# Forming the rank products of four chunks on GpSimd instead of VectorE

## The chip, the cores and the metric

One Trainium2 chip, all 8 of its cores. Each core works on one image of the batch and exchanges nothing with the others. The metric is the device time of the slowest core, in microseconds. On a core five engines run beside each other and meet at semaphores alone: TensorE (PE), VectorE (DVE), ScalarE (ACT), GpSimd (POOL) and SyncE (SP), which here only issues transfers.

## What is computed

The input `x` is f32, 8 x 256 x 64 x 64 (batch, channels, height, width). Cut to what matters:

```python
x = x + conv3x3_mean(ln_c(x))            # ln over the 256 channels, each channel's 3x3 mean
t = to_tokens(x)                         # 4096 tokens of 256
n = ln_t(t)                              # the token normalised over its 256
a = argmax(n[16:32] > 0.5); b = argmax(n[48:64] > 0.5); c = argmax(n[32:48] > 0.5)
m_add = n[0] > .5 and n[1] > .5;  m_sub = n[0] > .5 and not n[1] > .5 and n[2] > .5
# two small nets (add, sub) of three layers of 80, at two positions, on (a, b), (c, c) and n[65], n[66]
y = net_add if m_add else net_sub if m_sub else ...
out = n;  out[64:80] += 2 * onehot(round(y.result at 0));  out[72:88] += ...;  out[80] += carry
x = from_tokens(t + out)
```

Each argmax over 16 marks is a "first mark that is set": the kernel multiplies the 16 marks (0 or 1) by the ranks 16, 15, ... 1 and takes the largest.

## The kernel before

A core holds its image as `x1` with 128 partitions (two columns of 64 rows) and 32 slots of 256 channels. Slots are taken in three staggers: five A_CHUNKS for the first normalisation, 16 groups of two slots for the convolution (PE, by band matrices), and five B_CHUNKS (slots 0 to 6, 6 to 14, 14 to 22, 22 to 28, 28 to 32; below "chunk 0" to "chunk 4") for everything on tokens. The order of the instructions on each engine is written out by hand, and a semaphore counts each step. An engine works strictly in its order, so an instruction that waits holds all behind it.

For the tokens of one chunk `b` the work goes through four engines:

- DVE, from the statistics of the convolved slots: `out_threshold` and `out_gain` (the second of its two instructions, L529, raises `fin_ready`), `marks` (L535: `g`, the 64 marks of each token, raises `g_ready`), `ranks` (L544: `gw`, the product of the last 48 marks with the rank table `rankb`, raises `gw_ready`) and `first_marks` (L550: `top`, the largest of each 16, raises `top_ready`). `gw` is one buffer for all chunks. In chunk 4 `marks` stands behind `out_gain`, elsewhere ahead of it.
- POOL: `operators` (some ten small instructions from L319 on: `ut`, `val`, `u`, `msk` ...; it waits for `fin_ready` first, and its third instruction, L323, raises `u_read`), then `features` (L352 to L362: `hit`, `val`, `feat`; it waits for `top_ready` and raises `feat_ready`). POOL also carries a part of the split of the normalised slots into two f16 parts, `low` (L271), which DVE does for other slots, and the results of chunks 0 and 3.
- PE: `features_in` (L1083, transposes of `feat`, waits for `feat_ready`), `layer1` (L1098), `layer2` (L1109), `layer2_rest` (L1119), `layer3` (L1129 and L1135), between the convolutions (L1061 to L1069), whose inputs the `low` parts are.
- ACT: `features_out` (L901, copies the transposed features to `featT` for `layer1`), `hidden1` and `hidden2` (L910, L917, L924), `norm` (L877), the square roots, and `scale_out` (L893), which scales `x1` in place and so waits for `u_read`: POOL must have read its columns.

The stretches of the written order that matter here are, on DVE, `marks(1), out_gain(1), ranks(1), in_gain(4), in_shift(4), add_convolution(8), x1_statistics(7), low(v, 2), first_marks(1)` (L683 to L691) and `marks(2), out_gain(2), ranks(2), token_major(0), add_convolution(12), low(v, 4), first_marks(2)` (L704 to L710). On POOL it is `norm(24), operators(1), features(1), low(3), operators(2), features(2), operators(3), features(3), operators(4), features(4), result(0), result(3)` (L829 to L840). On ACT it is `scale_out(9), hidden1(1, 2), hidden1(1, 3), hidden2(1, 0), scale_out(3), out_root_of(3), hidden2(1, 1), hidden2_rest(1), scale_out(6), features_out(2)` (L986 to L995), and on PE `convolve(10), layer2(0, 3), convolve(11), features_in(1), layer3(0), layer1(1, 0)` (L1161 to L1166).

Of the kernel before, what the change touches and what calls it, by code (L numbers as in the profile page):

```python
# [8 lines left out]
ALU = mybir.AluOpType  # L9
# [9 lines left out]
P = 2 * H  # L19
# [6 lines left out]
B_CHUNKS = ((0, 6), (6, 14), (14, 22), (22, 28), (28, 32))  # L26
# [17 lines left out]
ALU_LO, AX_LO, OP_COL, OUT_LO, OUT_HI, CARRY = 16, 48, 65, 64, 72, 80  # L44
NIB = 16
GC = AX_LO + NIB
# [55 lines left out]
def piece_of(slot):  # L102
    return next(i for i, (lo, hi) in enumerate(PIECES) if lo <= slot < hi)


def chunk_of(slot):
    return next(a for a, (lo, hi) in enumerate(A_CHUNKS) if lo <= slot < hi)
# [11 lines left out]
def build(nc, x_d, weights_d, cst_d, halves_d, band_d, bandf_d, out_d):  # L119
    with ExitStack() as ctx:  # L120
        def sb(name, shape, dt):
            return ctx.enter_context(nc.sbuf_tensor(name, shape, dt))

        def sem(name):
            return ctx.enter_context(nc.semaphore(name))
# [11 lines left out]
        rankb = halves[:, P // 2:(P + 3 * NIB) // 2].bitcast(BF16)  # L137
# [24 lines left out]
        g = sb("g", [P, SLOTS, GC], BF16)  # L162
        gw = sb("gw", [P, B_MAX, 3 * NIB], BF16)
# [34 lines left out]
        halves_loaded = sem("halves_loaded")  # L198
# [21 lines left out]
        g_ready = sem("g_ready")  # L220
        gw_ready = sem("gw_ready")
        top_ready = sem("top_ready")
# [18 lines left out]
        def over(ap, shape):  # L241
            return ap.broadcast_to(shape)
# [6 lines left out]
        def wait_split_normalised(eng, i):  # L249
            lo, hi = SPLITS[i]  # L250
            for p in sorted({piece_of(j) for j in range(lo, hi)}):
                wait_normalised(eng, p)

        def norm(eng, j):

            eng.wait_ge(norm_ready, chunk_of(j) + 1)
            eng.tensor_scalar(xn[:, j, :], x1[:, j, :], norm_gain[:, j:j + 1], norm_shift[:, j:j + 1], ALU.mult,
                              ALU.add).then_inc(n_ready[piece_of(j)], 1)
# [6 lines left out]
        def low(eng, i):  # L265

            lo, hi = SPLITS[i]
            own = slice(lo - SPLIT_LO, hi - SPLIT_LO)
            wait_split_normalised(eng, i)
            eng.wait_ge(hi_ready[i], 1)  # L270
            eng.tensor_tensor(nlo[:, own, :], xn[:, lo:hi, :], nhi[:, own, :], ALU.subtract).then_inc(lo_ready[i], 1)  # L271
# [37 lines left out]
        def operators(eng, fc, b):  # L309

            lo, hi = B_CHUNKS[b]
            n = hi - lo
            mean, r = out_stat[:, lo:hi, 1:2], rstd[:, lo:hi].unsqueeze(2)
            two = [P, n, 2]
            eng.wait_ge(fin_ready, b + 1)
            if b:

                eng.wait_ge(feat_ready, b)
            fc.count(eng.tensor_tensor(ut[:, 0:n, :], x1[:, lo:hi, OP_COL:OP_COL + 2], over(mean, two), ALU.subtract))  # L319
            fc.wait()  # L320
            parts = [val[:, lo:hi, 2 * j:2 * j + 2] for j in range(PARTS)]
            fc.count(eng.tensor_tensor(parts[0], ut[:, 0:n, :], over(r, two), ALU.mult))
            eng.tensor_tensor(u[:, 0:n, :], ut[:, 0:n, :], over(r, two), ALU.mult).then_inc(u_read, 1)  # L323

            eng.wait_ge(g_ready, b + 1)
            four = [P, n, 2, 2]
            mark, kinds = g[:, lo:hi, 0:1].unsqueeze(3), g[:, lo:hi, 1:3].unsqueeze(3)
            fc.count(eng.tensor_tensor(msk[:, lo:hi, :].rearrange("p w (k d) -> p w k d", k=2), over(mark, four),
                                       over(kinds, four), ALU.mult))
            eng.wait_ge(u_read, b + 1)  # L330
            fc.wait()
            add, sub = msk[:, lo:hi, 0:2], msk[:, lo:hi, 2:4]
            fc.count(eng.tensor_tensor(xres[:, 0:n, :], u[:, 0:n, :], parts[0], ALU.subtract))
            fc.count(eng.tensor_tensor(parts[1], u[:, 0:n, :], parts[0], ALU.subtract))
            fc.count(eng.tensor_tensor(both[:, 0:n, :], add, sub, ALU.mult))
            fc.wait()
            fc.count(eng.tensor_tensor(parts[2], xres[:, 0:n, :], parts[1], ALU.subtract))
            fc.count(eng.tensor_tensor(sub, sub, both[:, 0:n, :], ALU.subtract))
            fc.wait()
            fc.count(eng.tensor_tensor(active[:, lo:hi], msk[:, lo:hi, 0], msk[:, lo:hi, 2], ALU.add))  # L340

        def features(eng, fc, b):

            lo, hi = B_CHUNKS[b]
            n = hi - lo
            two = [P, n, 2]
            if b == 0:
                eng.wait_ge(feat_zeroed, 2)
                eng.wait_ge(ones_set, 1)
            eng.wait_ge(top_ready, b + 1)  # L350
            rank = top[:, lo:hi, :]
            fc.count(eng.tensor_scalar(hit16[:, 0:n, :], rank, 1.0, float(NIB), ALU.min, ALU.mult))  # L352
            fc.wait()
            eng.tensor_tensor(val[:, lo:hi, V_LO:V_LO + 2], hit16[:, 0:n, 0:3:2], rank[:, :, 0:3:2], ALU.subtract)
            fc.count(eng.tensor_tensor(val[:, lo:hi, V_HI:V_HI + 2], over(hit16[:, 0:n, 1:2], two),
                                       over(rank[:, :, 1:2], two), ALU.subtract))
            fc.wait()
            shape = [P, n, PARTS, NV]
            by_part = feat[:, lo:hi, :].rearrange("p w (j r) -> p w j r", r=QUAD)
            for m in range(PIPES):  # L360
                mask = msk[:, lo:hi, 2 * m:2 * m + 1].unsqueeze(3)
                ins = eng.tensor_tensor(by_part[:, :, 0:PARTS, m * NV:(m + 1) * NV],  # L362
                                        over(val[:, lo:hi, :].unsqueeze(2), shape), over(mask, shape), ALU.mult)
                if m == 0:
                    fc.count(ins)
            ins.then_inc(feat_ready, 1)
# [51 lines left out]
        def _(v):  # L418
# [32 lines left out]
            def x1_statistics(gr):  # L451
                v.wait_ge(x1_done, gr + 1)
                out_st.count(v.bn_stats(out_stat[:, gr * GROUP:(gr + 1) * GROUP, :].rearrange("p w n -> p (w n)"),  # L453
                                        x1[:, gr * GROUP:(gr + 1) * GROUP, :].rearrange("p w c -> p c w")))
                out_stats_by[gr] = out_st.n
# [31 lines left out]
            def in_gain(a):  # L487
                cols = slice(*A_CHUNKS[a])
                after("in_deviation", a)
                v.reciprocal(norm_gain[:, cols], in_sd[:, cols]).then_inc(in_gain_ready, 1)  # L490
# [34 lines left out]
            def out_gain(b):  # L525
                cols = slice(*B_CHUNKS[b])
                after("out_rstd", b)
                ln.count(v.tensor_scalar(gain[:, cols], rstd[:, cols], 1.0, None, ALU.add))
                v.scalar_tensor_tensor(shift[:, cols], out_stat[:, cols, 1], -1.0, rstd[:, cols], ALU.mult,  # L529
                                       ALU.mult).then_inc(fin_ready, 1)  # L530
# [8 lines left out]
            def ranks(b):  # L539
                lo, hi = B_CHUNKS[b]  # L540
                if b == 0:
                    v.wait_ge(halves_loaded, 16)
                v.wait_ge(g_ready, b + 1)
                v.tensor_tensor(gw[:, 0:hi - lo, :], g[:, lo:hi, ALU_LO:GC],  # L544
                                over(rankb[:, :].unsqueeze(1), [P, hi - lo, 3 * NIB]), ALU.mult).then_inc(gw_ready, 1)
# [7 lines left out]
            def token_major(b):  # L553

                lo, hi = B_CHUNKS[b]
                v.wait_ge(l3_done, b + 1)
                v.transpose(yt[:, lo * QUAD:hi * QUAD], ps[:, BANK_Y, 0:(hi - lo) * QUAD]).then_inc(y_read, 1)  # L557
# [124 lines left out]
            in_deviation(4)  # L682
            marks(1)  # L683
            out_gain(1)
            ranks(1)
            in_gain(4)
            in_shift(4)
            add_convolution(8)
# [14 lines left out]
            out_threshold(2)  # L703
            marks(2)  # L704
            out_gain(2)
            ranks(2)
            token_major(0)
            add_convolution(12)
            low(v, 4)
# [8 lines left out]
            out_threshold(3)  # L718
            marks(3)
            out_gain(3)  # L720
            ranks(3)
            x1_statistics(14)
            scale_out(v, 7)
            add_convolution(15)
# [9 lines left out]
            out_gain(4)  # L734
            marks(4)
            chosen(1)
            ranks(4)
            first_marks(4)
            digits(1)
            result(1)  # L740
# [12 lines left out]
        def _(pool):  # L753
            fc = Chain(pool, feat_steps)


            def weights_rest():
                pool.wait_ge(w1_first_ready, 1)
# [68 lines left out]
            features(pool, fc, 0)  # L827
            low(pool, 1)
            norm(pool, 24)  # L829
            operators(pool, fc, 1)  # L830
            features(pool, fc, 1)
            low(pool, 3)
            operators(pool, fc, 2)
            features(pool, fc, 2)
            operators(pool, fc, 3)
            features(pool, fc, 3)
            operators(pool, fc, 4)
            features(pool, fc, 4)
            result(0)
# [466 lines left out]
```

## Time and profile before

| | |
|---|---|
| time, median of 2 runs | 80.11 us (79.99 to 80.23) |
| the profiled execution | 80.23 us |
| its span on the slowest core (7) | 78.3 us |
| spans of the 8 cores | 76.7 to 78.3 us |
| busy: PE, ACT, DVE, POOL | 68.8, 58.8, 55.8, 40.9 us |

The profile is that of one execution. Its span runs from the first to the last instruction of a core; the rest of the time lies around it. Starts are in us from the span's start. Consecutive instructions of one engine overlap a little in the rows, since each is shown with its pipeline.

### The profile page before, as it was taken

The page shows a single profiled execution, that of the slowest core. Times are in us where ns is not written, and L with a number is a line of the kernel's source. Part 1 is how long each engine was busy: PE and PEld are TensorE (multiplying, and loading weights), DVE is VectorE, ACT ScalarE, POOL GpSimd, SP SyncE. Part 2 cuts the span into 40 slices and gives each one's busy share as a digit, 9 for nine tenths or more (in the row PEclk, how much of TensorE's full clock was granted, in tenths as well). Part 3 has the DMA queues.
Part 4 walks back from the last instruction along what each step waited for, and adds up shares of the span by engine and source line. Part 5 has one row for each costly group of instructions (what it writes and reads, how often), then busy time and mean ns, then how long its engine had stood idle before and what let it go on. Part 6 is the DMA issues. An engine that isn't in the chain of part 4 may idle for free.

```text
span 78.3 us, 1393 instructions; the slowest of 8 cores (76.7 to 78.3 us)
## 1 busy us (share of the span) xinstructions
PE 68.8 (88%) x388; PEld 27.7 (35%) x388; DVE 55.8 (71%) x171; ACT 58.8 (75%) x123; POOL 40.9 (52%) x117
## 2 busy tenths in 40 slices
PE   3999995999979994999999999999999999999100
PEld 1334442211222213333365332545434553657000
DVE  1025557999999999999999997965998058310650
ACT  6100119991994999999999999989999999988200
POOL 7300000030993889349892787376267879068700
PEclk9999999999999999999999999999999999999955
DMA  0989999997000000000000000000717545897284
GB/s 7 214 178 255 282 329 316 345 298 288 1 0 4 0 0 0 0 0 8 4 4 0 0 0 8 0 0 0 235 33 201 170 141 166 230 290 217 85 247 141
DMA packets 9943, 9.20 MB, mean 117 GB/s; under 512 B 592, under 2 KB 9040, under 8 KB 9680
## 3 DMA queue, kind: packets, MB, share of 16 engines
q1 hardware_dynamic: 9936, 9.12, 40.3%
q8 instruction: 3, 0.05, 0.3%
q14 instruction: 4, 0.03, 0.2%
HBM read 4.92 MB, written 4.19 MB: 116 GB/s over the span
## 4 chain that ended last, share of the span: by engine, by line
PE 58%; DVE 13%; DMA 11%; ACT 9%; issue 2%; SPq 2%; ACTq 0%
PE ps L1109 19%; DMA x<-x 11%; PE ps L1061 8%; PE ps L1066 7%; PE ps L1098 6%; ACT xn L877 5%; PE ps L1135 5%; PE ps L1119 5%; PE ps L1129 5%; DVE in_stat L441 4%; DVE x L448 2%; PE ps L1083 2%; DVE out_stat L453 2%; ACT x L893 1%; ACT nhi L883 1%
## 5 line engine op out<-in xcount | busy, mean ns | idle before, releaser
L877 ACT ACTIVATE xn<-x,norm_shift,norm_gain 128x256 f32<-128x256 f32 x26 | 13.9, 590 | 5.9 <-DVE norm_shift L495 5.9
L1109 PE MATMUL ps<-h,wsb 128*128 128x384 f32 (+2 forms) x40 | 17.4, 529 | 0.0
L893 ACT ACTIVATE x<-x,shift,gain 128x256 f32<-128x256 f32 x28 | 15.1, 596 | 0.0
L441 DVE BATCH_NORM_STATS2 in_stat<-x 128x6 f32<-128x512 f32 x16 | 10.6, 693 | 6.2 <-DMA x<-x 6.2
L1040 PE MATMUL ps<-blank 128*128 128x512 bf16 x40 | 11.3, 453 | 1.2 <-DVE blank L425 1.2
L448 DVE TENSOR_TENSOR x<-ps,x 128x512 f32<-128x512 f32 x16 | 10.8, 677 | 1.1 <-PE ps L1069 1.0
L453 DVE BATCH_NORM_STATS2 out_stat<-x 128x6 f32<-128x512 f32 x16 | 10.8, 691 | 0.0
L917 ACT ACTIVATE h<-ps 128x512 f32<-128x512 f32 (+2 forms) x19 | 9.5, 513 | 0.3 <-PE ps L1109 0.2
L910 ACT ACTIVATE h<-ps 128x384 f32<-128x384 f32 (+2 forms) x19 | 9.1, 506 | 0.4 <-PE ps L1098 0.4
L1061 PE MATMUL ps<-xn,bandf 128*128 128x512 f32 x14 | 7.8, 642 | 1.4 <-ACT xn L877 1.4
L1069 PE MATMUL ps<-xn,bandf 128*64 128x512 f32 x14 | 7.5, 618 | 0.0
L759 POOL TENSOR_TENSOR w_rest<-wsb,w 128x256 f32<-128x256 f32 x1 | 0.7, 673 | 12.9 <-ACT w L850 12.9
L1109 PEld LDWEIGHTS ps<-h,wsb 128*128 128x128 f32 x40 | 6.2, 190 | 2.7 <-issue 2.5
L1040 PEld LDWEIGHTS ps<-blank 128*128 128x128 bf16 x40 | 4.4, 113 | 7.5 <-issue 3.3
L1098 PE MATMUL ps<-featT,w 128*128 128x192 bf16 (+2 forms) x40 | 6.2, 253 | 1.0 <-ACT featT L901 1.0
L1066 PE MATMUL ps<-xn,bandf 128*64 128x512 f32 (+1 forms) x14 | 7.1, 587 | 0.0
L271 POOL TENSOR_TENSOR nlo<-xn,nhi 128x1024 f16<-128x1024 f32 x3 | 6.4, 2135 | 0.1
L866 ACT ACTIVATE in_root<-in_stat,eps 128x6 f32<-128x6 f32 (+2 forms) x5 | 1.5, 299 | 6.0 <-DVE in_stat L441 6.0
L1098 PEld LDWEIGHTS ps<-featT,w 128*128 128x128 bf16 x40 | 3.0, 97 | 8.1 <-issue 6.5
L319 POOL TENSOR_TENSOR ut<-x,out_stat 128x12 f32<-128x12 f32 (+2 forms) x5 | 1.4, 273 | 8.4 <-DVE shift L529 8.4
L557 DVE STREAM_TRANSPOSE yt<-ps 128x192 f32<-128x192 f32 (+2 forms) x5 | 1.9, 387 | 5.1 <-PE ps L1135 5.1
L362 POOL TENSOR_TENSOR feat<-val,msk 128x198 bf16<-128x198 bf16 (+2 forms) x10 | 5.2, 546 | 0.4
(98 smaller groups left out, 131.2 us busy)
## 6 DMA issues: line engine op xcount, KB each, us to landing
x<-x SPq DMA_DIRECT2D x2, 1024.0 KB, 12.4
out<-x SPq DMA_DIRECT2D x4, 512.0 KB, 3.3
out<-x SPq DMA_DIRECT2D x4, 384.0 KB, 3.0
x<-x SPq DMA_DIRECT2D x2, 512.0 KB, 7.0
x<-x SPq DMA_DIRECT2D x1, 768.0 KB, 13.8
out<-x SPq DMA_DIRECT2D x2, 256.0 KB, 2.8
wsb<-w SPq DMA_DIRECT2D x1, 370.0 KB, 11.4
x<-x SPq DMA_DIRECT2D x1, 256.0 KB, 3.0
```

The costliest lines, as they stand in the source:

```text
L441: in_st.count(v.bn_stats(in_stat[:, j:j + 2, :].rearrange("p w n -> p (w n)"), x1[:, j:j + 2, :].rearrange("p w c -> p c w")))
L448: v.tensor_tensor(cols, ps[:, BANK_CONV + gr % 2, :].rearrange("p (w c) -> p w c", w=GROUP), cols, ALU.add).then_inc(x1_done, 1)
L453: out_st.count(v.bn_stats(out_stat[:, gr * GROUP:(gr + 1) * GROUP, :].rearrange("p w n -> p (w n)"), x1[:, gr * GROUP:(gr + 1) * GROUP, :] ...
L877: eng.activation(xn[:, j, :], x1[:, j, :], ACT.Identity, bias=norm_shift[:, j:j + 1], scale=norm_gain[:, j:j + 1]).then_inc(n_ready[piece_ ...
L893: ins = eng.activation(x1[:, k, :], x1[:, k, :], ACT.Identity, bias=shift[:, k:k + 1], scale=gain[:, k:k + 1])
L910: eng.activation(h1[:, q, 0:width_of(b)], ps[:, BANK_L1 + q % 2, 0:width_of(b)], ACT.Relu).then_inc(h1_ready[q], 1)
L917: eng.activation(h2[:, q, 0:width_of(b)], ps[:, BANK_L2 + q % 2, 0:width_of(b)], ACT.Relu).then_inc(h2_ready[q], 1)
L1040: pe.matmul(ps[:, BANK_Y, :], blank[:, 0:P], blank[:, :], start=True, stop=True)
L1061: pe.matmul(bank, rows[:, 0, :], src[:, k - base:k + GROUP - base, :], start=n == 0, stop=False)
L1066: pe.matmul(bank[0:H, skip:GROUP, :], rows[:, 1, 0:H], src[:, k - 1 + skip - base:k + 1 - base, :], start=False, stop=last)
L1098: ins = pe.matmul(ps[:, BANK_L1 + q % 2, m * half:(m + 1) * half], w1[:, m, :], featT[:, at:at + half], start=True, stop=True)
L1109: pe.matmul(ps[:, BANK_L2 + q % 2, 0:width_of(b)], w2[:, 0:MAIN], h1[:, q, 0:width_of(b)], start=True, stop=True).then_inc(l2_done, 1)
```

## The change

`ranks` of chunks 1 to 4 goes from DVE's order into POOL's. `ranks(0)` stays on DVE. On POOL it stands directly ahead of `operators` of its chunk, except that in chunk 1 `norm(24)` and in chunk 2 `low(3)` stand ahead of it as they stood ahead of `operators`. The instruction is the same, with the same operands. It waits for the marks of its chunk, and in addition for `top_ready` of the chunk before, since `gw` stays one buffer and DVE must have reduced the previous product. `first_marks` stays on DVE, and so does the order of everything else.

```diff
@@ on DVE
             marks(1)
             out_gain(1)
-            ranks(1)
             in_gain(4)
...
             marks(2)
             out_gain(2)
-            ranks(2)
             token_major(0)
...
             marks(3)
             out_gain(3)
-            ranks(3)
             x1_statistics(14)
...
             marks(4)
             chosen(1)
-            ranks(4)
             first_marks(4)
@@ on POOL
+            def ranks(b):
+                lo, hi = B_CHUNKS[b]
+                pool.wait_ge(halves_loaded, 16)
+                pool.wait_ge(g_ready, b + 1)
+                pool.wait_ge(top_ready, b)
+                pool.tensor_tensor(gw[:, 0:hi - lo, :], g[:, lo:hi, ALU_LO:GC],
+                                   over(rankb[:, :].unsqueeze(1), [P, hi - lo, 3 * NIB]), ALU.mult).then_inc(gw_ready, 1)
...
             norm(pool, 24)
+            ranks(1)
             operators(pool, fc, 1)
             features(pool, fc, 1)
             low(pool, 3)
+            ranks(2)
             operators(pool, fc, 2)
             features(pool, fc, 2)
+            ranks(3)
             operators(pool, fc, 3)
             features(pool, fc, 3)
+            ranks(4)
             operators(pool, fc, 4)
             features(pool, fc, 4)
             result(0)
```

## Rows read from the trace of the kernel before

**Rows 1.** The chain that ended last: start, length, what; first and last PE piece
```profile
31.11 0.49 PE ps L1098 x4
...
72.05 0.68 PE ps L1135 x16
```

**Rows 2.** The tile `gw`: durations in ns (min/median/max), first and last start, forms
```profile
L544 DVE TENSOR_TENSOR gw<-g,halves x5: 247/306/353, 25.1 to 58.2; 128x288 bf16<-128x288 bf16 x2, 128x384 bf16<-128x384 bf16 x2, 128x192 bf16<-128x192 bf16 x1
```

**Rows 3.** Groups by line and form on POOL: busy us, mean ns | idle before
```profile
L362 POOL TENSOR_TENSOR feat<-val,msk 128x264 bf16<-128x264 bf16 x4 | 2.5, 637 | 0.2
...
L801 POOL TENSOR_SCALAR hot<-hot 128x192 f32<-128x192 f32 x2 | 1.8, 876 | 0.2
...
L362 POOL TENSOR_TENSOR feat<-val,msk 128x132 bf16<-128x132 bf16 x2 | 0.8, 410 | 0.1
```

**Rows 4.** Timeline of DVE in chunk 1: start us, length us, instruction [idle before]
```profile
33.12 0.69 DVE L535 TENSOR_TENSOR g<-x,thr 128x512 bf16<-128x512 f32 x1
...
33.80 0.16 DVE L529 SCALAR_TENSOR_TENSOR shift<-out_stat,rstd 128x8 f32<-128x8 f32 x1
33.88 0.35 DVE L544 TENSOR_TENSOR gw<-g,halves 128x384 bf16<-128x384 bf16 x1
34.14 0.18 DVE L490 RECIPROCAL norm_gain<-in_sd 128x6 f32<-128x6 f32 x1
34.36 0.17 DVE L495 SCALAR_TENSOR_TENSOR norm_shift<-in_stat,norm_gain 128x6 f32<-128x6 f32 x1
...
35.66 1.20 DVE L271 TENSOR_TENSOR nlo<-xn,nhi 128x1024 f16<-128x1024 f32 x1
```

**Rows 5.** Timeline of POOL in chunk 1
```profile
34.05 0.27 POOL L319 TENSOR_TENSOR ut<-x,out_stat 128x16 f32<-128x16 f32 x1 [1.94 <-DVE shift L529]
...
35.78 1.17 POOL L337 TENSOR_TENSOR val<-xres,val 128x16 bf16<-128x16 f32 x1
...
38.37 1.23 POOL L362 TENSOR_TENSOR feat<-val,msk 128x264 bf16<-128x264 bf16 x2
```

**Rows 6.** Timeline of POOL and DVE, 21.7 to 24 us
```profile
21.75 2.14 POOL L271 TENSOR_TENSOR nlo<-xn,nhi 128x1024 f16<-128x1024 f32 x1
...
23.67 0.24 DVE L508 SCALAR_TENSOR_TENSOR out_quotient<-out_stat,out_quotient 128x6 f32<-128x6 f32 x1
```

**Rows 7.** Timeline: `feat` of chunk 0, and PE's transposes of chunks 0 and 1
```profile
28.47 1.00 POOL L362 TENSOR_TENSOR feat<-val,msk 128x198 bf16<-128x198 bf16 x2
...
29.62 0.49 PE L1083 MATMUL ps<-halves,feat 128*128 128x128 bf16 x6
...
39.91 0.62 PE L1083 MATMUL ps<-halves,feat 128*128 128x128 bf16 x8
```

**Rows 8.** Timeline of four engines in chunk 2, in order of time
```profile
43.84 0.22 POOL L323 TENSOR_TENSOR u<-ut,rstd 128x16 f32<-128x16 f32 x1
...
44.29 0.94 DVE L271 TENSOR_TENSOR nlo<-xn,nhi 128x768 f16<-128x768 f32 x1
44.33 1.10 ACT L893 ACTIVATE x<-x,shift,gain 128x256 f32<-128x256 f32 x2
...
47.38 1.23 POOL L362 TENSOR_TENSOR feat<-val,msk 128x264 bf16<-128x264 bf16 x2
...
49.78 0.61 PE L1083 MATMUL ps<-halves,feat 128*128 128x128 bf16 x8
...
50.44 1.02 ACT L901 ACTIVATE featT<-ps 128x1024 bf16<-128x1024 bf16 x1
...
52.22 0.61 PE L1098 MATMUL ps<-featT,w 128*128 128x256 bf16 x4
```

**Rows 9.** Timeline of POOL and PE in chunks 3 and 4
```profile
53.47 0.29 POOL L352 TENSOR_SCALAR hit<-top 128x18 f32<-128x18 f32 x1 [0.88 <-DVE top L550]
...
60.70 0.78 POOL L362 TENSOR_TENSOR feat<-val,msk 128x132 bf16<-128x132 bf16 x2
...
63.41 0.39 PE L1083 MATMUL ps<-halves,feat 128*128 128x128 bf16 x4
```

## The prediction

> **What bounds the kernel now.** I read the chain of waits first. From 31.11 us to 72.73 us it stays on TensorE: 94 pieces, the first and the last of which are [rows 1], 91 of them PE, the other three 0.23 us of "issue". Behind it stand 5.5 us that no part of this change touches (transposition, digits and store of chunk 4). So in the stretch where the change sits PE works back to back. A microsecond that is freed on DVE or POOL there buys nothing by itself, and a delay of PE goes to the end at full size. The table of waits then shows where PE is close to waiting: its weight loads name POOL's `feat` of chunk 1 as a releaser. The question is therefore how late the change makes that `feat`, and what else hangs on POOL.
>
> **What is taken from DVE.** The five products took 0.25 to 0.35 us each [rows 2]; four go. In chunk 1 the next DVE instruction began 0.26 us after the product had begun (33.88 to 34.14) [rows 4], so that much of DVE's order becomes free: some 1.0 us over four chunks. By the chain it stands beside PE work and is worth nothing at the end. If that cover were gone it would be worth at most 1.0 us.
>
> **What is put on POOL.** The trace has no such product on POOL. The nearest rows are POOL's own products of bf16 with a broadcast operand, `feat`: 637 ns for 264 elements and 410 ns for 132 [rows 3], so 1.72 ns for one element and 183 ns fixed. For 384 elements (chunks 1 and 2) that is 0.84 us, for 288 (chunk 3) 0.68, for 192 (chunk 4) 0.51. The bounds: below, that POOL is as fast as DVE, 0.35 us for 384 [rows 4]; above, the dearest per element of POOL's rows, `hot` with 876 ns for 192 [rows 3], so 3.6 ns for one and 1.57 us for 384. I take 0.84, since two inputs, type and broadcast are those of `feat`.
>
> The Trainium skill (GPSIMD Engine Reference, section 3.1) gives about 2.6 cycles an element for a two-input operation there, and calls DVE about twice as fast. [...]
>
> **Chunk 1, step by step.** Before, POOL was idle until `ut` at 34.05, released by the shift of `out_gain` (33.80 + 0.16 = 33.96), so 0.09 us of hand-over. Now `ranks(1)` stands ahead of `ut`. It waits for the marks, which end at 33.12 + 0.69 = 33.81, begins at 33.90 and ends at 34.74. `ut` begins there: 0.69 us late [rows 4, 5]. Its other new wait, for `first_marks(0)`, was met long before.
>
> What is queued behind the product on POOL is all of `operators(1)`, `features(1)` and `low(3)`. One thing on DVE also meets it. When DVE and POOL both read two SBUF operands, they exclude each other in this trace. POOL's L337, a step on 16 elements, took 1.17 us and ended at 36.95, 0.09 after DVE's `low(2)` (35.66 + 1.20 = 36.86) [rows 4, 5]. The other way round, DVE's L508 took 0.24 us and ended at 23.91, just behind POOL's `low(0)` (21.75 + 2.14 = 23.89) [rows 6]. So I expect `in_shift(4)`, two operands from SBUF, which stood at 34.36 + 0.17 = 34.53 and would now come 0.26 earlier, to be held until 34.74 and end near 34.78. DVE then loses 0.25 us here instead of winning 0.26, and `low(2)` ends at 37.11. POOL stands still until 37.20 and then has some 0.5 us of the steps up to L337 left, which ends near 37.7 in place of 36.95: 0.75 late. If `in_shift(4)` isn't held, `low(2)` comes earlier, cuts in sooner, and leaves more steps for later: again 0.7 to 0.8. I take 0.75.
>
> `feat` of chunk 1 ended at 38.37 + 1.23 = 39.60 [rows 5]; now at 40.35. The hand-over from POOL to PE is 0.15 us: in chunk 0 `feat` ended at 28.47 + 1.00 = 29.47 and the transposes began at 29.62. PE began those of chunk 1 at 39.91 [rows 7], so it had 0.16 us to spare, and now begins at 40.50. **That is 0.59 us of standing PE, the first term.** `low(2)` also feeds convolution 10, but a stall there of up to 0.25 us comes ahead of the same transposes and is contained in the 0.59.
>
> **Chunk 2.** `operators(2)` starts late by the same 0.69 us plus the 0.25 us of DVE, so `u` moves from 43.84 to 44.78. DVE's `low(4)`, at 44.29, moves by between 0.25 (DVE's own delay) and 0.6 us (PE's, through the sum of convolution 12 just ahead of it): 44.54 to 44.89 [rows 8]. So it is open which comes first. If `low(4)` does, `u` waits until about 45.9. That matters on ACT: `scale_out(9)`, at 44.33 before, waits for `u_read`, and the hidden layers and `features_out(2)` are queued behind it. ACT is then 1.57 us late. `features_out(2)` ended at 50.44 + 1.02 = 51.46; late by all of it, 53.03, and with 0.15 of hand-over 53.18. PE wants it at 52.22 + 0.59 = 52.81 [rows 8]. That is at most 0.37 us more, and nothing if ACT makes up 0.4 us in its waits on the way. If `u` comes first, ACT is late by some 0.7 us, `features_out(2)` ends at 52.2, and nothing is added. I count nothing here, and keep 0.37 for the range. The transposes of chunk 2 have room: `feat` ended at 47.38 + 1.23 = 48.61 and PE began at 49.78 [rows 8], 1.0 us to spare and 0.6 more by PE's own delay.
>
> The rule of the Trainium skill (SBUF — State Buffer, "Who interferes with whom") speaks against the change at this place: DVE with two SBUF inputs and a GpSimd operation that reads SBUF take turns on a shared port, whichever starts first keeping it for its whole instruction. Both pairs of rows above agree. Without it `u` would end near 45.0 whatever `low(4)` does, and the case of the 0.37 would fall away.
>
> **Chunks 3 and 4.** In chunk 3 the product costs POOL 0.68 less the 0.15 between marks and shift, 0.53 us, and POOL's `hit` had stood 0.88 us waiting for `top` [rows 9]: covered. In chunk 4 `feat` ended at 60.70 + 0.78 = 61.48 and PE took it at 63.41 [rows 9], 1.78 us to spare after the hand-over. The product (0.51), the marks that DVE forms behind the shift there, and what chunks 2 and 3 hand down (about 1 us) nearly fill that, and PE's own delay adds 0.59 of room. Covered, with little to spare if ACT was late. `result(0)` on POOL also comes later, but `result(3)` behind it waits for chunk 3 of PE anyway. The tail after 72.73 keeps its length.
>
> **The sum.** 80.23 us (the profiled execution: a span of 78.3 and 1.9 around it) + 0.59 = 80.82 us. That execution lies 0.12 us above the median of the runs shown, 80.11. I predict 80.8 us, 0.9% over the median.
>
> **Rivals.**
> - *Hidden.* POOL forms the product as fast as DVE, 0.35 us: `ut` comes 0.2 us late, `feat` 0.2 to 0.3, PE stands 0.1 us: 80.3. For it: PE had only just no wait. Against: no two-input row of POOL comes near that pace.
> - *ACT's backlog.* `low(4)` goes ahead of `u` and ACT makes nothing up: 80.82 + 0.37 = 81.2. For it: the two starts lie within 0.25 us. Against: ACT waited for PE at places on the way, which take up delay.
> - *DVE was the pace.* The 1.0 us freed reaches the end: 79.2. For it: DVE is dense up to 48 us and forms the sums that free PE's banks. Against: the chain has no DVE piece between 31.11 and 72.73.
> - *The other side: the product at the price of `hot`,* 1.57 us. The first term grows by 0.73 to 1.32. In chunk 2 the product then ends near 45.7, `low(4)` is already waiting and goes first, and `u` ends near 47.4; ACT is some 3.1 us late, `features_out(2)` ends by 54.6 and PE, due at 53.54, stands up to another 1.2 us. Between 81.6 and 82.7; with half of it, 82.1. It decides from a product of about 1.4 us on, where the sum passes 81.7. Against: `hot` is another operation on f32 with two scalars.
>
> **How the numbers follow.** The first case (80.6 to 81.0) has 0.50, hidden 0.20, the backlog 0.15, the dear product 0.10, DVE as the pace 0.05. The range takes in the first three: 80.1 to 81.4. Two per cent is 1.6 us, about what a measurement of this kernel can tell from no change; over 81.7 lies most of the dear product, 0.10; under 78.5 lies nothing that I can work out, 0.02; within, 0.88.
>
> **What would show it.** Right: in the changed profile POOL's product of 384 takes 0.8 to 0.9 us, `ut` of chunk 1 begins about 0.93 us after the marks end in place of 0.24, and the transposes of chunk 1 (L1083 of before) begin right behind POOL's `feat`, with PE shown as waiting for it. `in_shift(4)` shown longer than 0.17 us supports the exclusion. A wait of ACT's `scale_out(9)` for POOL's `u` shows the backlog, and a PE wait for `featT` of chunk 2 its price. It is wrong if the product is under 0.5 or over 1.2 us, if PE does not wait for `feat` of chunk 1, or if the chain runs through DVE between 31 and 72 us.

## The result and the profile after

The changed kernel takes 81.14 us (median; 80.86 to 81.48), the kernel before in the same session 80.03. The ratio is 1.0144, interval 1.0119 to 1.0169: by it the changed kernel is 1.15 us slower, where the sum had 0.59 us over its profiled execution and 0.7 us over the median of 80.11. The medians are of all executions, the ratios only of those in which no die ran slow. The time lies in the range of 80.1 to 81.4, on the forecast side.

The profiled core is now core 2. Its first layer 1 of chunk 0, where the two kernels still do the same, starts at 30.87 in place of 31.11 [rows 1], so 0.24 us is to be added to starts of after when they are set beside those of before. PE's and ACT's lines stand 9 higher than before, POOL's results 5 higher; POOL's product is L759. First the page of after: busy times, the chain by engine, and two groups (busy, mean ns of one | idle before, releaser).

```profile
PE 69.3 (87%) x388; PEld 27.7 (35%) x388; DVE 56.8 (72%) x167; ACT 58.8 (74%) x123; POOL 44.3 (56%) x121
...
PE 42%; DVE 25%; DMA 8%; POOL 7%; ACT 7%; issue 5%; SPq 0%; ACTq 0%; DVEq 0%; POOLq 0%
...
L902 ACT ACTIVATE x<-x,shift,gain 128x256 f32<-128x256 f32 x28 | 15.2, 602 | 1.5 <-POOL u L323 1.5
...
L759 POOL TENSOR_TENSOR gw<-g,halves 128x384 bf16<-128x384 bf16 (+2 forms) x4 | 3.1, 776 | 7.1 <-issue 7.1
```

POOL is 3.4 us busier. DVE has four instructions fewer and is still 1.0 us busier, so some of its instructions must take longer; the timeline below shows which. ACT has a new wait of 1.5 us, for POOL's `u`. Now the waits (total us, times, longest):

```profile
ACT x L902 <- POOL u L323: 1.5, 1, 1.5
...
PEld ps L1092 <- POOL feat L362: 1.0, 2, 0.7
...
PEld ps L1070 <- DVE nlo L271: 0.7, 1, 0.7
...
PE ps L1128 <- ACT h L919: 0.3, 1, 0.3
...
PE ps L1092 <- POOL feat L362: 0.2, 1, 0.2
```

PE has two waits that it had not before: its transposes (L1092) for POOL's `feat`, and `layer2_rest` (L1128) for ACT's hidden layer. The timeline of after shows the chain of each, chunk 1 from 33.71, chunk 2 from 40.16; it answers to [rows 4, 5, 7, 8].

```profile
30.87 0.49 PE L1107 MATMUL ps<-featT,w 128*128 128x192 bf16 x4 [0.99 <-ACT featT L910]
...
33.71 0.91 POOL L759 TENSOR_TENSOR gw<-g,halves 128x384 bf16<-128x384 bf16 x1 [1.85 <-issue]
...
33.86 0.78 DVE L495 SCALAR_TENSOR_TENSOR norm_shift<-in_stat,norm_gain 128x6 f32<-128x6 f32 x1
...
34.58 0.23 POOL L319 TENSOR_TENSOR ut<-x,out_stat 128x16 f32<-128x16 f32 x1
...
35.78 1.20 DVE L271 TENSOR_TENSOR nlo<-xn,nhi 128x1024 f16<-128x1024 f32 x1
...
35.81 1.26 POOL L334 TENSOR_TENSOR val<-u,val 128x16 bf16<-128x16 f32 x1
...
37.04 0.39 PE L1070 MATMUL ps<-nhi,band 128*128 128x512 f16 x1
...
38.97 1.23 POOL L362 TENSOR_TENSOR feat<-val,msk 128x264 bf16<-128x264 bf16 x2
...
40.16 2.13 POOL L271 TENSOR_TENSOR nlo<-xn,nhi 128x1024 f16<-128x1024 f32 x1
...
40.26 0.62 PE L1092 MATMUL ps<-halves,feat 128*128 128x128 bf16 x8 [0.23 <-POOL feat L362]
...
41.71 0.61 DVE L508 SCALAR_TENSOR_TENSOR out_quotient<-out_stat,out_quotient 128x8 f32<-128x8 f32 x1
...
42.44 0.41 DVE L257 TENSOR_SCALAR xn<-x,norm_gain,norm_shift 128x256 f32<-128x256 f32 x1
...
42.96 0.69 DVE L535 TENSOR_TENSOR g<-x,thr 128x512 bf16<-128x512 f32 x1
...
43.79 0.92 POOL L759 TENSOR_TENSOR gw<-g,halves 128x384 bf16<-128x384 bf16 x1 [1.49 <-issue]
...
44.60 0.94 DVE L271 TENSOR_TENSOR nlo<-xn,nhi 128x768 f16<-128x768 f32 x1
...
44.66 0.96 POOL L319 TENSOR_TENSOR ut<-x,out_stat 128x16 f32<-128x16 f32 x1
...
45.88 0.22 POOL L323 TENSOR_TENSOR u<-ut,rstd 128x16 f32<-128x16 f32 x1
...
46.22 1.09 ACT L902 ACTIVATE x<-x,shift,gain 128x256 f32<-128x256 f32 x2 [1.46 <-POOL u L323]
...
48.52 1.07 PE L1128 MATMUL ps<-h,wsb 128*32 128x512 f32 x8 [0.28 <-ACT h L919]
```

In chunk 1 DVE's `in_shift(4)` (L495) is held until POOL's product ends, `ut` begins behind the product, and `feat` ends at 40.20; PE begins 0.06 us later. In chunk 2 DVE's `out_quotient(2)` (L508) is held behind POOL's `low(3)`, the marks and the product come late, `low(4)` takes its turn just before `ut`, and `u` ends at 46.10. ACT's `scale_out(9)` waits for it, then comes the hidden layer that `layer2_rest(1)` needs.

PE's delay at the transposes is gathered at two places. Convolution 10 (L1070 at 37.04) begins 0.27 us late, since `low(2)` comes late from DVE; the wait for `feat` adds the rest. For comparison, the trace of before has these rows in the same stretch:

```profile
37.01 0.38 PE L1061 MATMUL ps<-nhi,band 128*128 128x512 f16 x1
...
39.56 2.13 POOL L271 TENSOR_TENSOR nlo<-xn,nhi 128x1024 f16<-128x1024 f32 x1
...
41.59 0.15 DVE L508 SCALAR_TENSOR_TENSOR out_quotient<-out_stat,out_quotient 128x8 f32<-128x8 f32 x1
...
42.38 0.69 DVE L535 TENSOR_TENSOR g<-x,thr 128x512 bf16<-128x512 f32 x1
...
43.31 0.28 POOL L319 TENSOR_TENSOR ut<-x,out_stat 128x16 f32<-128x16 f32 x1 [1.62 <-DVE shift L529]
```

The chain that ended last no longer stays on PE. From 26.10 to 48.52 it runs over DVE, POOL and ACT, and joins PE only at `layer2_rest(1)`. The 1.48 us that it calls "issue" behind `low(3)`, from 42.30 on, are for the most part POOL's wait for the marks, which end at 42.96 + 0.69 = 43.65. Some of its pieces (start, length, what):

```profile
40.20 2.10 POOL nlo L271
...
43.79 0.91 POOL gw L759
44.70 0.93 POOL ut L319
...
48.52 1.07 PE ps L1128 x8
```

To see where PE loses time, its starts are counted from the core's own first layer 1 of chunk 0, and the median over the 8 cores is set against that of the kernel before. The columns are how much later three groups begin, in us, and the ratio of the times.

| kernel | transposes of chunk 1 | layer2_rest(1) | last transposition on DVE | ratio (interval) |
|---|---|---|---|---|
| changed | 0.58 | 0.94 | 1.06 | 1.0144 (1.0119 to 1.0169) |
| e1: chunk 1 only | 0.59 | 0.59 | 0.58 | 1.0060 (1.0036 to 1.0084) |
| e2: chunk 2 only | 0.00 | 0.02 | 0.16 | 1.0023 (0.9997 to 1.0048) |
| e3: chunks 3 and 4 only | 0.00 | 0.01 | 0.00 | 0.9999 (0.9976 to 1.0021) |
| e4: scale_out(9) later | 0.59 | 0.59 | 0.82 | 1.0087 (1.0068 to 1.0106) |
| e5: product behind in_shift | 0.89 | 1.24 | 1.38 | 1.0197 (1.0171 to 1.0224) |
| e6: half of chunk 1 | 0.27 | 0.63 | 0.74 | 1.0087 (1.0064 to 1.0109) |
| e7: chunk 1 twice | 1.51 | 1.86 | 1.98 | 1.0275 (1.0244 to 1.0307) |
| e8: all but chunk 1 | 0.00 | 0.02 | 0.16 | 1.0016 (0.9996 to 1.0037) |
| e9: low(4) later | 0.58 | 0.59 | 0.56 | 1.0126 (1.0018 to 1.0235) |
| e10: norm(31) first | 0.59 | 0.95 | 1.07 | 1.0122 (1.0057 to 1.0187) |
| e11: as e9, again | 0.59 | 0.60 | 0.58 | 1.0068 (1.0046 to 1.0090) |
| e12: all but chunk 1, low(4) later | 0.01 | 0.00 | -0.02 | 1.0033 (1.0010 to 1.0056) |

The changed kernel's loss is 0.58 us at the transposes of chunk 1, 0.36 at `layer2_rest(1)` and 0.12 after it, 1.06 in all. The remaining 0.1 us of its time is not located. Below, the 0.58 is called the first term and the 0.36 the second.

### The profile page after: what moved, and what is told of

Same layout as the page of the kernel before. It is cut to its first block, busy times and chain, and to the rows that moved or that the text cites. A ratio compares the mean times of both kernels' runs of the same rounds, so it can differ in the third digit from the quotient of the medians.

```text
span 79.2 us, 1397 instructions; the slowest of 8 cores (78.1 to 79.2 us)
## 1 busy us (share of the span) xinstructions
PE 69.3 (87%) x388; PEld 27.7 (35%) x388; DVE 56.8 (72%) x167; ACT 58.8 (74%) x123; POOL 44.3 (56%) x121
## 4 chain that ended last, share of the span: by engine, by line
PE 42%; DVE 25%; DMA 8%; POOL 7%; ACT 7%; issue 5%; SPq 0%; ACTq 0%; DVEq 0%; POOLq 0%
PE ps L1118 13%; DMA x<-x 8%; PE ps L1070 6%; DVE out_stat L453 6%; DVE in_stat L441 5%; DVE x L448 5%; PE ps L1075 5%; PE ps L1128 4%; PE ps L1144 4%; PE ps L1138 4%; PE ps L1107 3%; POOL nlo L271 3%; ACT xn L886 3%; DVE nlo L271 1%; POOL xn L257 1%
## 5 line engine op out<-in xcount | busy, mean ns | idle before, releaser
L1070 PE MATMUL ps<-xn,bandf 128*128 128x512 f32 x14 | 7.8, 642 | 1.1 <-ACT xn L886 1.1
L759 POOL TENSOR_TENSOR gw<-g,halves 128x384 bf16<-128x384 bf16 (+2 forms) x4 | 3.1, 776 | 7.1 <-issue 7.1
```

Source lines behind the costliest of these rows:

```text
L1070: pe.matmul(bank, rows[:, 0, :], src[:, k - base:k + GROUP - base, :], start=n == 0, stop=False)
```

## The experiments

My theory after the result was that two waits make the loss: PE for `feat` of chunk 1, and ACT for `u` of chunk 2. The rivals were that the held instructions of DVE carry it, that each product costs an equal part, and, for e5 to e7, that the first term does not follow POOL.

### e1 to e3: which chunk

Each kernel leaves the products of the other chunks on DVE. The edit of e1:

```diff
 on POOL
-            ranks(2)
             operators(pool, fc, 2)
-            ranks(3)
             operators(pool, fc, 3)
-            ranks(4)
             operators(pool, fc, 4)
 on DVE: ranks(2), ranks(3), ranks(4) back in their old places
```

> Only the product of chunk 1 goes to POOL; those of chunks 2 to 4 stay on DVE. Two-waits theory: PE's transposes of chunk 1 stand 0.58 us behind POOL's feat as in the changed kernel, while in chunk 2 POOL reads u before low(4) comes, so ACT's scale_out(9) isn't held and layer2_rest(1) adds nothing: 0.6 to 0.75 us over the kernel before, about 80.7. Rival 'held DVE': the instructions of DVE that are held behind POOL (in_shift(4), 0.78 us, and out_quotient(2), 0.61 us) carry the loss; both are still held here, so nearly the whole 1.1 us stays. Rival 'equal parts': each of the four products costs a quarter, 0.3 us.

> Only the product of chunk 2 goes to POOL. Two-waits theory: u is again behind low(4) and ACT's scale_out(9) waits some 1.2 us for it, but from the start of scale_out(9) to layer2_rest(1) on PE the changed kernel took 2.30 us, so with scale_out(9) near 45.5 (on the clock of the kernel before) layer2_rest(1) is due at 47.8, where it stood before: 0 to 0.2 us over the kernel before. The wait of ACT costs PE only because chunk 1 makes it later still. Rival 'additive': the 0.36 us that layer2_rest(1) adds in the changed kernel appear here too, or more, since PE is not late yet. Rival 'equal parts': 0.3 us.

> Only the products of chunks 3 and 4 go to POOL. Two-waits theory: feat of chunk 3 waits for first_marks anyway and feat of chunk 4 has 1.8 us to spare, so the time is that of the kernel before, within 0.1 us. Rival 'equal parts': 0.55 us over it.

Chunk 1 alone costs 0.59 us at the transposes, and nothing is added or given back behind that. Chunks 3 and 4 cost nothing. Chunk 2 alone costs 0.02 us at `layer2_rest(1)` and 0.16 by the end, and the interval of its ratio includes 1. "Equal parts" falls. So does "held DVE": e1 has both held instructions (in its trace `out_quotient(2)` takes 0.61 us too) and lacks the second term. The timeline of e1 in chunk 2 shows why:

```profile
44.63 0.22 POOL L323 TENSOR_TENSOR u<-ut,rstd 128x16 f32<-128x16 f32 x1
...
44.96 1.10 ACT L902 ACTIVATE x<-x,shift,gain 128x256 f32<-128x256 f32 x2
45.08 0.94 DVE L271 TENSOR_TENSOR nlo<-xn,nhi 128x768 f16<-128x768 f32 x1
```

`u` is read before `low(4)` begins, and ACT has no wait. In e2, `u` comes behind `low(4)`, which holds the step ahead of it (`val`, L322), but `out_quotient(2)` is not held:

```profile
41.61 0.15 DVE L508 SCALAR_TENSOR_TENSOR out_quotient<-out_stat,out_quotient 128x8 f32<-128x8 f32 x1
...
45.52 1.09 ACT L902 ACTIVATE x<-x,shift,gain 128x256 f32<-128x256 f32 x2 [1.08 <-POOL u L323]
```

ACT's wait of 1.08 us cost `layer2_rest(1)` 0.02 us; the wait of 1.46 in the changed kernel cost 0.36. The differences, 0.38 and 0.34, suggest that ACT's order takes up nearly 1.1 us and passes on the rest.

### e4 and e9: the second term, from ACT's side and from DVE's

e4 takes ACT's wait out of the way of the hidden layers; e9 lets POOL read `u` before `low(4)`.

```diff
 e4, on ACT
-            scale_out(act, 9)
             hidden1(act, 1, 2)
             hidden1(act, 1, 3)
             hidden2(act, 1, 0)
+            scale_out(act, 9)
 e9, on DVE
-            low(v, 4)
             first_marks(2)
             x1_statistics(12)
+            low(v, 4)
```

> All four products on POOL as in the changed kernel; on ACT scale_out(9), which waits for u, goes behind hidden1(1, 2), hidden1(1, 3) and hidden2(1, 0). Two-waits theory: layer2_rest(1) finds its inputs and the second stall (0.36 us) goes, with the 0.1 us that follows it in chunk 3; the first (0.58) stays: 0.6 to 0.75 us over the kernel before. Rival 'held DVE': DVE's held instructions are as before, the time stays at 1.1 us over. Rival 'equal parts' has no reason for a change either.

> As the changed kernel, but on DVE low(4) goes behind first_marks(2) and x1_statistics(12), so that POOL reads u before it. Theory of the second term (u behind low(4) holds ACT's scale_out(9), and that holds layer2_rest(1)): scale_out(9) begins some 0.8 us earlier, layer2_rest(1) stands only the 0.58 us of chunk 1 late, the time is 0.6 to 0.75 us over the kernel before. Rival: it is the product of chunk 2 itself, not low(4), that makes u too late; then the time stays at 1.06.

> The kernel of e9 once more, for its time: its trace showed layer2_rest(1) only 0.59 us late and the last transposition 0.57 us late, but the interval of its time was wide. Two-waits theory: 0.6 to 0.7 us over the kernel before, a ratio of 1.006 to 1.010. If the time is at 1.012 or above, PE's place in the trace doesn't carry over to the time.

In both, `layer2_rest(1)` is only as late as the transposes ahead of it, 0.59: the second term is gone. In e4 another 0.23 us is lost later, which I had not expected; its time, 1.0087 or 0.70 us, is still within the 0.6 to 0.75 expected. In the profiled core of e4 it is lost in chunk 3, where PE's `layer2(2, 2)` begins at 57.45, just behind the end of ACT's `hidden1(2, 2)` (56.77 + 0.62). In e9 nothing is lost behind the first term. The first time of e9 had a wide interval; e11 is the same kernel, and gives 1.0068. The timeline of e9 on core 0 (the profiled core of e11 shows the same wait of ACT, 0.71 us):

```profile
44.50 0.22 POOL L323 TENSOR_TENSOR u<-ut,rstd 128x16 f32<-128x16 f32 x1
...
44.83 1.09 ACT L902 ACTIVATE x<-x,shift,gain 128x256 f32<-128x256 f32 x2 [0.71 <-POOL u L323]
...
45.17 0.94 DVE L271 TENSOR_TENSOR nlo<-xn,nhi 128x768 f16<-128x768 f32 x1
```

The product of chunk 2 on POOL by itself makes ACT wait 0.71 us, which ACT takes up. It is the turn of `low(4)` on top that PE feels.

### e5 to e7: the first term

e5 removes the hold of DVE by letting POOL's product wait for `in_shift(4)`. e6 halves POOL's product and e7 doubles it (the first of the two goes into a buffer that nothing reads).

```diff
 e5, on POOL in ranks(b)
+                if b == 1:
+                    pool.wait_ge(norm_ready, 5)
 e6, on DVE behind out_gain(1): slots 0 to 4 of the chunk
+            ranks_half(1)
 e6, on POOL, with first = 4 in chunk 1 (slots 4 to 8) and 0 elsewhere
-                pool.tensor_tensor(gw[:, 0:hi - lo, :], g[:, lo:hi, ALU_LO:GC],
+                pool.tensor_tensor(gw[:, first:hi - lo, :], g[:, lo + first:hi, ALU_LO:GC],
...
 e7, on POOL for b == 1, ahead of the product
+                    pool.tensor_tensor(gx[:, 0:hi - lo, :], g[:, lo:hi, ALU_LO:GC],
...
```

In e6 DVE's `first_marks(1)` waits for both halves.

> As the changed kernel, but POOL's product of chunk 1 also waits for norm_ready of in_shift(4), so that DVE's in_shift(4) is no longer held behind it; the product begins some 0.4 us later. Feat theory (the first term is POOL's lateness with feat): DVE and low(2) come 0.6 us earlier, but feat comes 0.3 us later, PE's transposes of chunk 1 stand 0.9 us behind those of the kernel before in place of 0.58, and the time rises to 1.3 to 1.4 us over the kernel before. Rival 'held DVE': without the hold the time falls by 0.3 us or more, to 0.8 over the kernel before or less.

> As the changed kernel, but half of the product of chunk 1 (4 of 8 slots, 192 elements) is formed on DVE, in its old place; POOL forms the other half. Feat theory: POOL's product takes 0.55 in place of 0.91 us, feat comes 0.36 us earlier, the transposes of chunk 1 stand 0.22 us late in place of 0.58; in chunk 2 u is still behind low(4), and layer2_rest(1) adds about 0.3: 0.6 us over the kernel before in all. If the first term did not follow the product's length, the transposes would stay 0.58 late and the time at 1.06.

> As the changed kernel, but POOL forms the product of chunk 1 twice, first into a buffer that nothing reads. Feat theory: 0.87 us more ahead of operators(1) on POOL, all of it on PE: transposes of chunk 1 1.45 us late, the time 1.9 us over the kernel before (2.4%). If part of the lateness were taken up on the way, less than 1.6.

In e5 `in_shift(4)` is not held, `low(2)` comes earlier, and PE's transposes are later still, by the 0.3 us that `feat` comes later. Its timeline:

```profile
33.93 0.17 DVE L495 SCALAR_TENSOR_TENSOR norm_shift<-in_stat,norm_gain 128x6 f32<-128x6 f32 x1
...
40.64 0.62 PE L1094 MATMUL ps<-halves,feat 128*128 128x128 bf16 x8 [0.81 <-POOL feat L362]
...
41.43 1.27 DVE L508 SCALAR_TENSOR_TENSOR out_quotient<-out_stat,out_quotient 128x8 f32<-128x8 f32 x1
```

So taking the hold of `in_shift(4)` away does not take away the first term, and convolution 10 is on time in e5: the transposes follow `feat`. With half the product the transposes are 0.27 us late, with one 0.58, in e5 0.89 and with two 1.51; `feat` ends 0.52, 0.83, 1.14 and 1.76 us late, each time 0.25 us more. Whether the hold has a share in the lateness of `feat` itself e5 does not show: its product begins 0.48 us later than in the changed kernel, and its `feat` ends only 0.31 us later. The second product adds 0.93, the length of a product (0.91). The first costs less, because PE had a spare stretch that it uses up. The second term stays at 0.35 or 0.36 in e5, e6 and e7.

### e10: the hold of out_quotient(2)

```diff
 on DVE
+            norm(v, 31)
             out_quotient(2)
             out_deviation(2)
-            norm(v, 31)
```

> As the changed kernel, but on DVE norm(31) goes ahead of out_quotient(2), which POOL's low(3) held for 0.45 us in the changed kernel. If that hold makes the second term what it is, then out_quotient(2) is held some 0.1 us only, the marks of chunk 2 and u come 0.2 to 0.35 us earlier, and the second term falls from 0.36 to 0.0 to 0.2: 0.75 to 0.95 us over the kernel before. Rival: low(4) follows PE's convolution 12 and not DVE's marks, so u ends where it did and the time stays at 1.06.

The edit did not take the hold away. The timeline of e10:

```profile
41.82 0.73 DVE L257 TENSOR_SCALAR xn<-x,norm_gain,norm_shift 128x256 f32<-128x256 f32 x1
42.47 0.15 DVE L508 SCALAR_TENSOR_TENSOR out_quotient<-out_stat,out_quotient 128x8 f32<-128x8 f32 x1
```

`norm(31)` itself is now held: 0.73 us, where it took 0.41 in the changed kernel, and `out_quotient(2)` runs free behind it. The marks of chunk 2 come as late as in the changed kernel (0.82 us, there 0.81), and the second term stays (0.95 - 0.59 = 0.36), so this run does not decide between its two expectations. What share of the second term the hold has stays open. In e2 and e8, where nothing holds DVE there, the term is 0.02; but these also lack the product of chunk 1.

What the traces do show is that the second term goes with how late `u` of chunk 2 ends, counted as in the table, when PE's own delay at the transposes is taken off. That is 1.69 us in the changed kernel and the same within 0.01 in e5, e6, e7 and e10, with a term of 0.35 or 0.36. It is 1.35 in e2 and 1.34 in e8, with 0.02, and 0.95 or less in e1, e9, e11 and e12, with 0.01 or nothing. In e4 it is 1.69 too, but there ACT's hidden layers no longer stand behind the wait.

### e8 and e12: without chunk 1

e8 is the changed kernel with `ranks(1)` back on DVE; e12 has the edit of e9 as well.

> The products of chunks 2, 3 and 4 on POOL, that of chunk 1 on DVE. Two-waits theory: as with chunk 2 alone, ACT waits 1.1 us for u and PE loses only 0.1 to 0.2 us in chunks 3 and 4: 0.1 to 0.3 us over the kernel before, so that chunk 1 is the only one whose product must not move. Rival 'equal parts': 0.8 us.

> Both corrections: the product of chunk 1 back on DVE, those of chunks 2 to 4 on POOL, low(4) on DVE behind first_marks(2) and x1_statistics(12). Two-waits theory: neither wait is left, the time is that of the kernel before within 0.15 us; and DVE, which now forms three products fewer, makes nothing faster, since PE works back to back. Rival 'DVE was the pace': up to 0.7 us faster than before.

In e8 PE is 0.16 us later at the end, as in e2, and the time is within its uncertainty of the kernel before. In e12 PE stands at all three places of the table where it stood before, within 0.02 us, though DVE forms three products fewer, and its chain stays on PE from 31 to 72 us as before. "DVE was the pace" falls: nothing came earlier. Its time is nevertheless 1.0033, 0.26 us. No row of its profile shows where, and none need do so: the profiled execution took 80.00 us, one of the shortest of this kernel. That is left open. No version that was run beats the kernel before.

## Why the prediction was right and wrong

- **PE bounds, DVE's relief is worth nothing.** Right for DVE's relief: e12 takes three products from DVE and PE's starts don't move. But I had named a chain that runs through DVE between 31 and 72 us as a sign of being wrong, and in the changed kernel it does, up to 40.20, and then over POOL and ACT up to 48.52. It follows the work that came late, and says that PE no longer worked back to back there; it doesn't say that DVE had become the pace.
- **The price of the product.** A little low. Forecast were 0.84, 0.68 and 0.51 us for 384, 288 and 192 elements; measured are 0.91, 0.73 and 0.55. From the longest and the shortest it is 1.90 ns an element and 0.18 us fixed. `feat`'s slope of 1.72 was not that of a plain product. The Trainium skill (GPSIMD Engine Reference, section 3.1) states about 2.6 cycles an element for a two-input operation; an estimate from that figure at the page's 1.2 GHz is 2.17 ns an element, above what was measured.
- **in_shift(4) is held.** Right: 0.78 us in place of 0.17 [rows 4], ending at 34.64 with the product's end at 34.62. The further claim, that the first term is the same with the hold or without, was not tested: e5 removes the hold only at the price of a product that begins 0.48 us later, and its term was 0.89. That a stall of convolution 10 is contained in the first term was right: 0.27 us of it stands there.
- **The first term, 0.59 us.** Measured 0.58, but by two sizes whose errors cancel. `feat` came 0.84 us late, not 0.75: it ends 40.20 - 30.87 = 9.33 after the first layer 1, before 39.60 - 31.11 = 8.49. And PE had 0.25 us to spare, not 0.16, because its hand-over from POOL is 0.06 us (40.20 to 40.26), not the 0.15 read off chunk 0 [rows 7]. 0.84 - 0.25 = 0.59. The mechanism was right; that the number agrees to 0.01 us is luck.
- **Chunk 2: "I count nothing here, and keep 0.37 for the range".** This is the step that failed. `low(4)` did go first, the case of the backlog to which I gave 0.15, and it cost 0.36 us at `layer2_rest(1)` and the rest later. Two things were missed. I looked only at `features_out(2)` as the piece of ACT that PE waits for; PE waits earlier, for `hidden1(1, 3)` at `layer2_rest(1)`. And I moved DVE's marks of chunk 2 by the 0.25 us of `in_shift(4)` alone. They came 0.82 us later: 42.96 - 30.87 = 12.09 us after the first layer 1 of chunk 0, where the trace of before has them at 42.38, so 42.38 - 31.11 = 11.27. `low(3)`, late behind `feat`, now ran into `out_quotient(2)` and held it for 0.61 us in place of 0.15. The rule that I had applied in chunk 1 I did not apply again where the moved work itself moved other work.
- **Which of u and low(4) comes first.** Left open in the forecast, with a row for each side. In the trace it was not `u` but `ut`, two steps ahead of it, that stood behind `low(4)` (44.60 and 44.66).
- **Chunks 3 and 4 covered.** Right: e3 shows no change. The 0.12 us that the changed kernel loses behind `layer2_rest(1)` stands in e2 and e8 too and is gone in e9 and e12, so it comes from chunk 2, not from these products.
- **The rivals.** The backlog's time of 81.2 is near what came (81.14), and so are its order and its wait of ACT, but not its place: PE has no wait for `featT` of chunk 2. Its 0.37 us, worked out for `features_out(2)`, and the 0.36 measured at `layer2_rest(1)` are close by chance. The 81.14 us lie within the range, though the loss was nearly twice the one forecast. "Hidden" fell with the product's price, "dear product" too (0.91 us, not 1.57), and "DVE was the pace" with e12.

The rule of the Trainium skill that spoke against the change (SBUF — State Buffer, "Who interferes with whom") decided the second term: DVE's `low(4)` and POOL's `ut` took turns, and the trace agrees, `ut` taking 0.96 us in place of 0.28 in chunk 2 of the trace of before. That engines meet at semaphores alone, as the first section has it, is thus too strong for DVE and POOL.

## What to carry to other kernels

Work that is moved to a less busy engine joins a queue there: ask first what stands behind it in that engine's order and who waits for each of these, the third instruction as well as the last. Then move the other instructions that come late by it too, and look at every place where a late one now meets a DVE instruction with SBUF operands. An engine that is not the bound (here DVE) gives nothing back when it is relieved, but the engine that takes the work can still make the bound wait.

## What was unexpected of the hardware

- A one-tensor operation of DVE was held behind POOL too: `norm(31)`, f32 with two per-partition scalars, took 0.73 us in e10 in place of 0.41 while POOL's `low(3)` ran. All eight cores show 0.73 to 0.75. So not only instructions with two tensor operands are held. The Trainium skill (SBUF — State Buffer, "Who interferes with whom") states that `tensor_scalar` can enter a mode that uses the shared port; the row fits that, though no row shows in which mode it ran.
- In the changed kernel a DVE instruction that waited behind a POOL instruction got its turn before POOL's next one: POOL's product ended at 44.71, DVE's `low(4)`, shown from 44.60, then ran at its full pace, and POOL's `ut`, shown from 44.66, ended only at 45.62. It is one place in the order; whether this is so elsewhere is not shown.
- ACT took up a wait of 1.08 us with a cost to `layer2_rest(1)` of only 0.02 us (e2), though in the trace of before it has no wait at that place [rows 8].
